# Value products for two key tiles in a row, with four exponential buffers

### What does this kernel compute?

```python
qp = (q @ Wq + bq).reshape(b, s, HEADS, DK).transpose(0, 2, 1, 3)
kp = k @ Wk + bk
vp = v @ Wv + bv
scores = jnp.einsum('bhqd,bkd->bhqk', qp, kp)
attn = jax.nn.softmax(scores, axis=-1)
out = jnp.einsum('bhqk,bkd->bhqd', attn, vp)
```

### Which lines change?

The value products of two key tiles are issued one after the other, after the scores and units of each even tile but the first; the odd tiles have none. Tile 12's product is issued alone in tile 0 of the next pass. The exponential buffers are four instead of two; the two new ones lie in scratch memory.

```diff
-RING, SLOTS, QBUFS, PBUFS = 4, 3, 3, 2
+RING, SLOTS, QBUFS, PBUFS = 4, 3, 3, 4
...
-
-        PB = [Z[:, k * NT // 2:(k + 1) * NT // 2, :].rearrange("p a b -> p (a b)").rearrange("p (j c) -> p j c", j=NB) for k in range(2)]
+        more = [SCR[:, 0:NT * D].rearrange("p (j c) -> p j c", j=NB), scr([NB, 512])]
+
+        PB = [Z[:, k * NT // 2:(k + 1) * NT // 2, :].rearrange("p a b -> p (a b)").rearrange("p (j c) -> p j c", j=NB) for k in range(2)] + more
...
-                        if kt >= LAG:
-                            weigh(p, kt - LAG)
-                        elif p:
-                            weigh(p - 1, KT + kt - LAG)
+                        if kt and kt % 2 == 0:
+                            weigh(p, kt - 2)
+                            weigh(p, kt - 1)
+                        elif p and kt == 0:
+                            weigh(p - 1, KT - 1)
```

### What does the profiler show before the change?

How to read it: one execution, slowest core, us unless ns; L and a number is a source line. 1 busy time by engine, 2 the same in 40 slices (tenths; PEclk the granted TensorE clock), 3 DMA queues, 4 the chain that set the end, 5 groups by cost and what they waited for, 6 DMA issues and landing times. The chain is left out here.

```text
span 887.0 us, 16045 instructions
## 1 busy us (share of the span) xinstructions
PE 794.5 (90%) x5820; PEld 332.7 (38%) x5820; DVE 683.9 (77%) x1342; ACT 572.9 (65%) x1143; POOL 131.1 (15%) x296
## 2 busy tenths in 40 slices
PE   3884699923989999999999999999999999987897
PEld 2463488811113333333333333333333333235455
DVE  4364688774989999999999999999999997005543
ACT  2665355424008888888888888888888888963420
POOL 2167677222000000000000000000000000000000
PEclk9998699956559999999999999999999999998999
DMA  5242000001200000000000000000000000000000
GB/s 173 75 140 54 1 1 0 0 1 42 55 21 1 15 8 11 16 8 11 15 9 10 15 14 5 15 15 4 15 17 3 16 2 1 2 1 1 0 24 25
DMA packets 19913, 18.65 MB, mean 21 GB/s; under 512 B 6904, under 2 KB 16128, under 8 KB 19840
## 3 DMA queue, kind: packets, MB, share of 16 engines
q1 hardware_dynamic: 19840, 17.70, 7.1%
HBM read 14.46 MB, written 2.62 MB: 19 GB/s over the span
## 5 line engine op out<-in xcount | busy, mean ns | idle before, releaser
L1345 DVE TENSOR_REDUCE XS<-PS 128x1 f32<-128x512 f32 (+1 forms) x832 | 498.6, 662 | 36.7 <-PE PS L1443 35.0
L1290 ACT ACTIVATE Z<-PS 128x512 f32<-128x512 f32 x832 | 429.8, 602 | 74.1 <-PE PS L1481 71.5
L1443 PE MATMUL PS<-KSall,SCR 64*128 64x512 bf16 x768 | 269.1, 404 | 14.9 <-DMA SCR<-q_parts 14.3
L1481 PE MATMUL PS<-SCR,XS 64*128 64x512 bf16 x832 | 232.4, 378 | 2.7 <-DMA SCR<-XS 2.7
L1471 PE MATMUL PS<-SCR,KSall 64*128 64x512 bf16 x832 | 234.4, 381 | 0.0
L1490 PE MATMUL PS<-Z,Vall 128*32 128x512 f32 x1664 | 221.6, 605 | 0.6 <-ACT Z L1290 0.6
L1471 PEld LDWEIGHTS PS<-SCR,KSall 64*128 64x128 bf16 x832 | 59.2, 94 | 174.9 <-ACT Z L1290 149.0
L1443 PEld LDWEIGHTS PS<-KSall,SCR 64*128 64x128 bf16 x768 | 59.0, 94 | 105.4 <-DVE XS L1345 69.7
L1481 PEld LDWEIGHTS PS<-SCR,XS 64*128 64x128 bf16 x832 | 62.3, 95 | 50.0 <-DMA SCR<-XS 3.2
L1407 POOL TENSOR_TENSOR ONall<-XS 128x32 f32<-128x32 f32 x64 | 13.3, 240 | 369.1 <-PE PS L1481 327.9
L1490 PEld LDWEIGHTS PS<-Z,Vall 128*32 128x32 f32 x1664 | 32.8, 108 | 50.0 <-ACT Z L1290 40.5
(11 more groups left out here) (227 smaller groups left out, 816.9 us busy)
## 6 DMA issues: line engine op xcount, KB each, us to landing
SCR<-in_ctx SPq DMA_DIRECT2D x8, 768.0 KB
SCR<-q_parts SPq DMA_DIRECT2D x64, 48.0 KB
q_parts<-SCR SPq DMA_DIRECT2D x48, 32.0 KB
X<-in_x SPq DMA_DIRECT2D x2, 512.0 KB, 4.8
SCR<-q_parts SPq DMA_DIRECT2D x32, 32.0 KB
out<-X SPq DMA_DIRECT2D x4, 256.0 KB, 2.3
SCR<-q_parts SPq DMA_DIRECT2D x32, 16.0 KB
SCR<-XS SPq DMA_DIRECT2D x32, 6.0 KB
```

Of the source, the lines that this page charges most:

```text
L1290: nc.scalar.activation(PB[(p * KT + kt) % PBUFS][:, j, :], bank(fill_bank(n)), ACT.Exp).then_inc(fill_taken, 1)
L1345: nc.vector.tensor_reduce(out, of, axis=AX.X, op=ALU.max, negate=True).then_inc(unit_taken, 1)
L1443: last = nc.tensor.matmul(bank(slot), Q[:, qt * P:(qt + 1) * P], K[:, s * 512:(s + 1) * 512], start=True, stop=True)
L1481: nc.tensor.matmul(bank(fill_bank(n)), KSR[p // 2 % 2][rows, kt * P:(kt + 1) * P], QR[p % QBUFS][rows, j // 2 * 512:(j // 2 + 1) * 512], s ...
```

### How long did it take before?

| | before |
|---|---|
| median of 3 runs | 894.75 us (887.41 to 896.26) |
| the profiled execution | 888.78 us |
| its span | 887.0 us |
| PE busy | 794.5 us (90%) |
| DVE busy | 683.9 us (77%) |
| ACT busy | 572.9 us (65%) |
| reductions L1345, 832 of them | 498.6 us busy, 36.7 us idle before them |
| exponentials L1290, 832 | 429.8 us busy, 74.1 us idle before them |
| value products L1490, 1664 instructions | 221.6 us busy |

### What was predicted before the run?

The prediction took TensorE and VectorE to bound each other in passes with maxima and scores. About 4.1 us more a pass over about 14.6 passes made 60 us; from 894.75 us it forecast 953 us, range 925 to 975.

### What happened to the run time?

Change in run time: +6.5%.

The kernel after takes 951.5 us (median of 4 runs, 947.76 to 953.32) against 894.68 us before (median of 4, 887.41 to 896.26). The ratio is 1.0647, with a 95% interval of 1.0578 to 1.0716: about 57 us slower. Its lines are numbered one higher in the attention (L1346 for the reductions, L1291 for the exponentials, L1444 for the units, L1491 for the value products) and two higher in the last stage.

A forecast was written before the change was run, and what follows sets the result against it.

The forecast's parts named there:

- a pause of TensorE that the slots cover today: Between a tile's last unit and the next one reaching VectorE: 1.74 us, just inside the 1.87 us three full slots last.
- Its own terms: Passes with maxima beside scores: 4 x 0.92 + 0.3 + 0.15 = 4.1 us each, about 14.6 passes, so 60 us more.
- What the second product adds to the pause: In every second TensorE pause, a second value product: 0.86 to 1.0 us more, nearly all past what the slots cover.
- The cost of a plain pair: Two key tiles in passes with maxima and scores: about 5.9 us instead of 5.0, entered as 0.92 us more.
- The step that failed: VectorE in passes with maxima: reduces without a pause, 12 reductions in 7.48 us, 0.623 us each, 2.49 us a tile.
- The allowance for two of the six pairs in a pass: Two cheaper pairs, near the short reductions and at the transposes, where VectorE idles 0.75 and 0.60 us: 0.3 and 0.15 us.
- In the tail without them, VectorE doesn't bind and I expect nothing: Last tiles, which take no maxima beside the scores: VectorE doesn't bind there, so no change in time.
- The other side named in the prediction: TensorE alone sets the period; each of 88 pairs saves about 0.3 us, about 869 us; faster by over 1%: 0.06.

### Why was the prediction right, and which of its sizes were off?

Main cause of the measured outcome: two value products in a row hold TensorE for 2.17 us between two units (the banks of scores from which VectorE takes the maxima), where one held it for 1.31. The three PSUM slots for units hold at most 1.80 us of VectorE's work (three reductions of 0.60 us), of which 1.65 us are left when the last unit goes out, against the 2.60 us until the next unit reaches it. VectorE then starves (0.87 us of idle in its row) in a plain pair of tiles, which takes 5.74 us instead of 5.00. The passes that make units grew by 51 us in all, of the 57 us between the medians. It is shown by taking the parts away. With four buffers and the old order the kernel took 890.95 us (before: 891.17). With the pair kept and the reductions cut to half their columns a pair fell to 5.15 us and the kernel to 901.16, of which 10 us belong to the reductions ahead of the first pass and not to the pairs. With the exponentials cut instead the pair stayed at 5.75 us, and a fourth slot then brought it to 5.15 and the kernel from 933.87 to 909.26. With both cut, paired and single products took the same for two tiles, 4.81 and 4.80 us.

Point by point:

- The prediction was slower, 953 us; measured were 951.5. The direction and the mechanism, a pause of TensorE that the slots cover today and no longer cover with a second product in it, were right. Its own terms give 894.75 + 60 = 955 us; where the other 2 us went it doesn't say.
- What the second product adds to the pause was put at 0.86 to 1.0 us. It adds 0.86 (1.31 to 2.17 us), the low end.
- The cost of a plain pair was mis-sized: about 5.9 us and 0.92 more were forecast, 5.74 and 0.74 measured. The step that failed was to read 0.623 us, the mean of 12 reductions in 7.48 us, as VectorE's own pace, and from it that VectorE worked without a pause. A reduction takes 0.60 us when units wait for it. The kernel before was not held by VectorE's throughput, then: a tile of four needs 2.40 us of it and took 2.50. What set the 2.50 us was a circle: first unit, its reduction, the slot that comes free, the last unit, the product, the next first unit. A row merges a run of reductions and hides a gap of about 0.10 us in every tile (405.56 to 406.26 us between two reductions in the kernel before, where fed ones are 0.60 apart). So the pause was already 0.10 us longer than what the slots cover, and not just inside it as the prediction had it. The pair brings one gap of 0.95 us, 0.09 more than the 0.86 added, and takes away two of 0.10: 0.75 us.
- So the pass grew by 3.53 us and not 4.1, and the passes with units by 51 us and not 60. The allowance for two of the six pairs in a pass, put at 0.3 and 0.15 us because VectorE idled there before in any case, was of the right kind: gaps of 0.75 and 0.60 us that were there before are gone or merged into the new ones.
- "In the tail without them, VectorE doesn't bind and I expect nothing" was wrong. The 18 tiles without units took 6.8 us longer. There ScalarE is the one that starves, in the same way: while TensorE makes two products no scores come, and what stands in the four score banks runs out.

ScalarE in order of time shows it, before:

```profile
768.79 4.11 ACT L1290 ACTIVATE Z<-PS 128x512 f32<-128x512 f32 x8 [0.18 <-PE PS L1481]
773.08 4.11 ACT L1290 ACTIVATE Z<-PS 128x512 f32<-128x512 f32 x8 [0.18 <-PE PS L1481]
```

and after:

```profile
825.89 4.03 ACT L1291 ACTIVATE Z<-PS 128x512 f32<-128x512 f32 x8 [1.12 <-PE PS L1482]
831.04 4.03 ACT L1291 ACTIVATE SCR<-PS 128x512 f32<-128x512 f32 x8 [1.12 <-PE PS L1482]
```

Eight exponentials, two tiles, came every 4.29 us before and come every 5.15 us after; some eight pairs of 0.86 us are the 6.8 us. With the exponentials cut to half their columns this stretch fell from 48.2 to 40.1 us and a plain pair in it to 4.29; with the reductions cut and the exponentials whole it stayed at 48.2. The prediction asked only whether VectorE binds there; ScalarE, with 0.18 us of idle in 4.29, was the engine to look at.

- The two errors, 9 us too many in the passes with units and 7 too few behind them, nearly cancelled. That the forecast lies within 2 us of the measured time is luck in that measure.
- The other side named in the prediction, that TensorE alone sets the period and a pair saves a switch, had no part in it. With both consumers cut short the pair saved nothing either (a pass of 31.8 us against 31.7 with single products). That is no clean test of the saving, as even there one unit of each pair went out 0.26 us late, for want of a slot, and 0.2 to 0.3 us is all that the pair would save.

The Trainium skill, Perfetto Trace Analysis, section Optimization Strategy, says that a gap which repeats on an engine that should be saturated can mean too little room in SBUF or PSUM for the next tile. The traces agree: the gap of 0.87 us before every second tile's reductions shrank to 0.27 us with one PSUM bank more for the units (the exponentials cut to half in both kernels).

### What carries over to other kernels?

Before a producer's side work is put together in one block, compare the longest stretch in which it then makes nothing, with the time on the way to the consumer added, with the slots times the consumer's time for one: here 2.17 + 0.43 us against 3 x 0.60. Where the two come close, as 1.31 + 0.43 did here, count from the rows when the last item goes out, since part of the slots' work has then been done (0.15 of the 1.80 us here). Do it for every consumer and for every stage, also the one in which another engine is the tight one, and take the consumer's pace from a stretch in which work waits for it (how far apart the producer's items go out when each waits for a slot), not from a mean over a run of rows. Where the banks are all in use, one more slot for one consumer is one less for another: here, with the exponentials cut to half, the fourth unit slot made a pair 0.6 us shorter and the last 18 tiles 5.6 us longer.

### What did the runs show of the hardware that was not expected?

- Weight loads and matmuls of a second value product directly behind the first cost 0.86 to 0.88 us, a product by itself 1.00 us until the next unit goes out and 0.31 us from the last unit to its own start. So the second product in a row adds 0.86 us between two units, where one apart makes them 1.31 us apart instead of 0.22, which is 1.09 us more (0.22 us is the distance over the end of a tile that has no product, in the kernel with reductions and exponentials cut to half). None of that saving reached the time here.
- TensorE's granted clock stayed at 1.00 from 400 to 800 us in the kernel after, though its work halts at a slot or a ring bank in every second tile. The Trainium skill, TensorE: Matmul & The Clock Gate, section A second HAM failure mode: psum-queue depth-cycling, tells of a kernel whose clock swung between its levels by small idle gaps at its PSUM queue; the gaps here, 0.21 us of TensorE idle for a slot, did not bring that on.
- A reduction of 256 columns takes about 0.40 us and one of 512 about 0.60 us when fed (4 in 1.62 us, 8 in 4.88 us), so half the columns save a third of the time.
